# Four-layer mixer block on eight cores: the router's vectors in the last gate chunk, down weights centred ahead of the state, no swapped projections, calls and banks laid out anew

## The chip, the cores and the metric

The kernel runs on the 8 cores of one Trainium2 chip. Each core takes one batch element of 1024 tokens by 128 channels and computes all four layers for it; the cores exchange nothing. The time is the device time of the slowest core, in microseconds (us), from one launch. Everything is in float32, or in the chip's rounded form of it (fp32r) for the expert weights.

## The reference, cut to what matters

Each of four layers adds a normalized result to the residual: `x = x + LN(layer(LN(x)))`.

```
q, k, v = split(LN(x) @ w_qkv.T); q, k = rope(q), rope(k)          # 16 heads of 8 channels
phi(t)  = exp(t @ sorf_features - |t|^2 / 2)                        # 32 features a head
out     = (phi(q) @ (phi(k).T @ v)) / (phi(q) @ sum phi(k)) @ w_out.T
layer 2: sigmoid(mix_r @ W_r) * (relu(mix_k @ W_k)^2 @ W_v), mix = mu * x + (1 - mu) * x_prev
layer 3: h_t = sigmoid(u_t Wl + bl) * h_(t-1) + u_t Wb;  y = h Wc + u * Dp
layer 4: scores = softmax(x @ gate_w.T); the two highest of 8 experts, renormalized, times 2.5
         y = sum_e w_e * (silu(x @ wg_e) * (x @ wu_e)) @ wd_e + shared expert
```

The sine part of the rotation needs, for each channel, the value of its neighbour in the pair. `|t|^2` is not changed by the rotation.

## The kernel before, in words

The 1024 tokens are 8 tiles of 128 (`NT`). Layer 1 (the functions `a_...`) works on two halves of four tiles (`a` = 0, 1); layers 2 and 3 (`b_...`, `c_...`) and the router (`r_...`) on four pairs of tiles (`c` = 0 to 3); the experts (`x_...`) on three blocks `XBLOCKS` of 256, 512 and 256 tokens. All calls of each engine stand in one hand-written list (the `@block` functions at the end), and an engine works its list strictly in order. Eight PSUM banks are dealt out by the tables `BANK_A` and `BANK`; `take` makes TensorE wait until the last reader of a bank is done.

Layer 1: `a_transpose_pe` and `a_xt_act` bring the normalized x into channel-major form. `a_linear_pe` projects queries or keys, `a_swapped_pe` projects them a second time with the rows of the weights exchanged in pairs. `a_squares_act` squares the swapped projection on ACT (L544), `a_cos_dve` (L551) and `a_sin_dve` (L559) multiply the two projections by cosines and sines, and `a_rope_dve` (L565) adds the products into `lsq`. `a_keys_pe` (L582) and `a_queries_pe` (L642) then multiply two parts, the rotated values and the squares, by `feat`, in groups of 32 channels that run side by side in the array. `feat` is laid out from a loaded pattern (`halves`, 256 KB) and the products of `sorf_scales_dve` (L436). ACT takes the exponentials (L590, L649). `a_state_pe` (L603, L607) sums keys by values, `a_state_mask_dve` (L614) masks the state, `a_state_transpose_pe` turns it, `a_state_dve` copies it. `a_heads_pe` (L665) applies it to the queries and `a_divide_dve` (L673, L676) divides.

Layers 2 and 3 alternate short steps on all engines. Norms are done in part by `ln_in` (L387), `ln_add` (L395), `ln_cov` (L332 and following) and on POOL by `ln_root` (L379).

The expert weights are kept as a high and a low fp32r part: `split_hi_act` (L483) and `split_lo_pool` (L489), four quarters of each of gate and up. `x_hidden_pe` makes one chunk of 128 hidden columns from three products (L990, L991, L993), `x_silu_act` (L999), `x_product_dve` (L1007) and `x_weigh_pool` (L1016, routed chunks alone) follow, and `x_down_pe` (L1029) adds the chunk to y. There are 14 chunks (`NJ`), the last (number 13) with 96 columns, visited in `ORDER`: the three of the shared expert first. Hidden banks are three, in rotation. `x_y_act` (L1035) copies y, and `x_transpose_pe` (L1043) turns it back with a product by the centring matrix, which takes the mean off. The router's logits are six small products a pair of tiles in `r_logits_pe` (L888, L889, L891), from `gate_hi` and `gate_lo`, which `router_weights_dve` makes. `keep_clock_pe` (L280) issues two products of zeros that nothing reads; eleven such calls stand in the list.

`centre_outputs_dve` (L447 to L451) takes the mean off two weight matrices; it waits for `mats`.

## Time and profile before

| what | value |
|---|---|
| median of 3 runs (lowest, highest) | 159.48 us (158.94, 160.05) |
| span of the profiled execution, slowest core (core 1) | 140.3 us |
| spans of the 8 cores | 139.5 to 140.3 us |
| mean granted TensorE clock, per core | 0.989 to 1.000 |
| busy: PE, weight loads, DVE, ACT, POOL | 129.5, 95.2, 89.5, 64.4, 83.6 us |
| of the span, before the first hidden chunk / experts / tail | 60.87 / 73.58 / 5.85 us |

The span runs from the first to the last instruction that the profiler saw on a core. The profile gives no other time of its own execution: beside the median of the runs it leaves 159.48 - 140.3 = 19.2 us around the span, and changes below are made in the span and carried to the median one to one. A busy PE is a modelled figure, since matmuls are pipelined.

### The profile page before, as it was taken

The numbers are of one execution on the slowest core, as the hardware profiler recorded it, in microseconds if no ns is written. First come the engines' busy times: TensorE is split into PE (matmuls) and PEld (weight loads), VectorE is DVE, ScalarE is ACT, GpSimd is POOL, SyncE is SP. The second block draws the span as 40 slices with busy tenths as digits, with TensorE's granted clock in tenths as the row PEclk, the third lists the DMA queues.
The fourth block names the chain that finished last, engine by engine and source line by source line (L and its number), as shares of the span: only waits on it lengthen the run. The fifth ranks groups of instructions, "written<-read, shape, count | busy, mean of one in ns | idle before, by whom it ended". The sixth has DMA issues, their size and how long they took to land.

```text
span 140.3 us, 2768 instructions; the slowest of 8 cores (139.5 to 140.3 us)
## 1 busy us (share of the span) xinstructions
PE 129.5 (92%) x960; PEld 95.2 (68%) x960; DVE 89.5 (64%) x310; ACT 64.4 (46%) x193; POOL 83.6 (60%) x123
## 2 busy tenths in 40 slices
PE   6999799999979879899999999999999999999950
PEld 2346299654346738699999887867676677899930
DVE  2466991059979997979977637881938535742331
ACT  4013449960663665486576322335172423454320
POOL 0615600483583598746499697806889775239761
PEclk9999999999999999999999999999999999999999
DMA  6699991000000000000000000000000001000012
GB/s 85 172 253 390 312 311 46 5 0 2 5 0 7 2 0 0 0 0 2 5 0 0 0 0 5 0 0 2 0 0 2 0 5 37 0 0 0 0 37 75
DMA packets 2717, 6.17 MB, mean 44 GB/s; under 512 B 272, under 2 KB 1296, under 8 KB 2704
## 3 DMA queue, kind: packets, MB, share of 16 engines
q1 hardware_dynamic: 2704, 6.01, 14.7%
q8 instruction: 7, 0.11, 0.3%
q14 instruction: 6, 0.05, 0.1%
HBM read 5.49 MB, written 0.52 MB: 43 GB/s over the span
## 4 chain that ended last, share of the span: by engine, by line
PE 68%; DVE 13%; ACT 5%; DMA 5%; issue 3%; POOL 2%; SPq 1%; POOLq 1%; DVEq 0%; ACTq 0%
PE bank L1029 17%; PE bank L990 10%; PE bank L993 9%; PE bank L991 9%; DMA xres<-x 5%; PE bank L582 3%; PE bank L642 3%; DVE den L673 2%; ACT qphi L649 2%; PE bank L665 2%; DVE xres L395 2%; PE bank L1043 1%; PE bank L842 1%; PE bank L603 1%; PE bank L607 1%
## 5 line engine op out<-in xcount | busy, mean ns | idle before, releaser
L1016 POOL TENSOR_TENSOR kphi<-kphi,wu_st 128x256 f32<-128x256 f32 (+1 forms) x33 | 29.6, 921 | 12.5 <-ACT wu_st L956 10.0
L1007 DVE TENSOR_TENSOR kphi<-bank,wg_st 128x256 f32<-128x256 f32 (+3 forms) x42 | 21.2, 510 | 17.4 <-PE bank L993 9.7
L999 ACT ACTIVATE wg_st<-bank 128x256 f32<-128x256 f32 (+3 forms) x42 | 19.0, 455 | 25.5 <-PE bank L993 22.5
L1029 PE MATMUL bank<-kphi,wd_sb 128*128 128x256 f32 (+3 forms) x84 | 29.7, 450 | 0.0
L990 PE MATMUL bank<-xh,wu_lo 128*128 128x256 f32 (+3 forms) x42 | 18.3, 435 | 0.0
L990 PE MATMUL bank<-xh,wg_lo 128*128 128x256 f32 (+3 forms) x42 | 17.7, 422 | 0.0
L1029 PEld LDWEIGHTS bank<-kphi,wd_sb 128*128 128x128 f32 (+1 forms) x84 | 14.4, 189 | 2.1 <-issue 0.5
L910 POOL TENSOR_TENSOR ew<-euler,ew 128x16 f32<-128x16 f32 x4 | 11.6, 2908 | 4.4 <-DVE ew L903 4.4
L993 PE MATMUL bank<-xl,wg_hi 128*128 128x256 f32 (+3 forms) x42 | 13.5, 321 | 0.0
L991 PE MATMUL bank<-xh,wg_hi 128*128 128x256 f32 (+3 forms) x42 | 13.4, 319 | 0.0
L991 PE MATMUL bank<-xh,wu_hi 128*128 128x256 f32 (+3 forms) x42 | 13.4, 319 | 0.0
L993 PE MATMUL bank<-xl,wu_hi 128*128 128x256 f32 (+3 forms) x42 | 13.4, 319 | 0.0
L323 ACT ACTIVATE yb<-bank 128x128 f32<-128x128 f32 x24 | 6.4, 278 | 9.4 <-PE bank L685 4.1
L489 POOL TENSOR_TENSOR wg_lo<-wg_st,wg_hi 128x440 fp32r<-128x440 f32 x4 | 4.4, 1118 | 9.5 <-ACT wg_hi L483 9.5
L991 PEld LDWEIGHTS bank<-xh,wu_hi 128*128 128x128 f32 (+1 forms) x42 | 7.9, 187 | 2.0 <-issue 1.5
L990 PEld LDWEIGHTS bank<-xh,wu_lo 128*128 128x128 f32 (+1 forms) x42 | 7.9, 187 | 1.9 <-issue 1.2
L990 PEld LDWEIGHTS bank<-xh,wg_lo 128*128 128x128 f32 (+1 forms) x42 | 7.9, 187 | 1.8 <-issue 0.7
L991 PEld LDWEIGHTS bank<-xh,wg_hi 128*128 128x128 f32 (+1 forms) x42 | 7.9, 187 | 1.6 <-issue 1.2
L993 PEld LDWEIGHTS bank<-xl,wg_hi 128*128 128x128 f32 (+1 forms) x42 | 7.8, 186 | 0.7
L993 PEld LDWEIGHTS bank<-xl,wu_hi 128*128 128x128 f32 (+1 forms) x42 | 7.8, 186 | 0.7
L673 DVE RECIPROCAL den<-bank 128x256 f32<-128x256 f32 x4 | 7.0, 1748 | 0.1
L280 PE MATMUL bank<-zeros 128*128 128x512 bf16 x22 | 6.3, 402 | 0.2 <-DVE xta L676 0.2
(183 smaller groups left out, 287.1 us busy)
## 6 DMA issues: line engine op xcount, KB each, us to landing
cos_sin<-rope SPq DMA_DIRECT2D x2, 512.0 KB, 8.6
wd_sb<-wd SPq DMA_DIRECT2D x1, 896.0 KB, 15.1
wg_st<-wg SPq DMA_DIRECT2D x1, 880.0 KB, 11.3
wu_st<-wu SPq DMA_DIRECT2D x1, 880.0 KB, 13.7
xres<-x SPq DMA_DIRECT2D x4, 128.0 KB, 4.5
out<-xres SPq DMA_DIRECT2D x4, 128.0 KB, 1.7
wqkv_sb<-wqkv SPq DMA_DIRECT2D x1, 320.0 KB, 6.7
mats_sb<-mats SPq DMA_DIRECT2D x1, 320.0 KB, 9.1
```

Of the source, the lines that this page charges most:

```text
L280: pe.matmul(banks[k][:, :], zeros[:, 0:P], zeros[:, :], start=True, stop=True)
L323: ins = act.activation(yb[:, i, :], y(i), ACT.Square, scale=D ** -0.5, accum_out=ln.mv[:, i, 1:2])
L489: pool.tensor_tensor(lo[:, s], st[:, s], hi[:, s].bitcast(F32), ALU.subtract).then_inc(s_lo[n], 1)
L673: dve.reciprocal(den[:, :], banks[BANK["dn", c]][:, 0:WC]).then_inc(a_den, 1)
L910: pool.tensor_tensor(ew[:, s, :], euler[:, :].rearrange("p (t e) -> p t e", t=TC), ew[:, s, :], ALU.pow).then_inc(r_exp, 1)
L990: pe.matmul(y, lo[:, c], xh[:, x_cols(b)], start=True, stop=False)
L991: pe.matmul(y, hi[:, c], xh[:, x_cols(b)], start=False, stop=False)
L993: pe.matmul(y, hi[:, c], xl[:, x_cols(b)], start=False, stop=True).then_inc(x_u if up else x_g, 1)
L999: act.activation(sil[0:m, n % SIL_RING, 0:x_wide(b)], banks[hidden_bank(b, k, 0)][0:m, 0:x_wide(b)], ACT.Silu).then_inc(x_sil, 1)
L1007: dve.tensor_tensor(gc[0:m, n % GU_RING, 0:x_wide(b)], banks[hidden_bank(b, k, 1)][0:m, 0:x_wide(b)], sil[0:m, n % SIL_RING, 0:x_wide(b)], ...
L1016: pool.tensor_tensor(z, z, cw[:, x_cols(b)], ALU.mult).then_inc(x_gc, 1)
L1029: pe.matmul(banks[Y_BANK][:, 0:x_wide(b)], wd_sb[0:m, j, :], gc[0:m, n % GU_RING, 0:x_wide(b)], start=(k == 0), stop=(k == NJ - 1)).then_i ...
```

## The change

- The swapped projections and the rope sum are gone. The features have three parts, `SQ`, `COS` and `SIN`: squares of the plain projection, its product with cosines, and its product with sines. `sorf_middle_dve`, `sorf_second_pe` and `sorf_scales_dve` make a second, pairwise exchanged set of features, by which the sine part is multiplied. `a_keys_pe` and `a_queries_pe` are called once for each part. ACT fills the square features itself (`own_halves_act`). Cosine and sine both wait for the square, since all three read one bank.
- The load of `halves` is gone and `wqkv` has three matrices instead of five.
- The router's 8 vectors stand behind the 96 columns of the last gate chunk, which is now first in `ORDER`. Its chunk has 104 rows, ACT copies the last 8 to `lgt`, and `r_logits_pe` turns them, two products a pair of tiles. `router_weights_dve` and its split are gone.
- `centre_down_dve` takes the mean over the output channels off the down weights on DVE, in two halves, ahead of `a_state_mask_dve`. `x_transpose_pe` becomes a plain transpose.
- The lists of calls and the bank tables are laid out anew. The number of `keep_clock_pe` calls stays eleven: two ahead of the projections instead of four, none between the first two `a_heads_pe` calls instead of two, and nine instead of five from there to the experts. `centre_outputs_dve` stands ahead of the first sines. DVE has `r_need`, `c_add(0)`, `r_in(0)` and `r_lo(0)` ahead of `c_in(1)`, and `b_ystats(2)` behind `r_in(0)`. PE has `b_key(3)`, `c_transpose(1)`, `c_in(1)` and `c_skip(1)` behind the first hidden chunk. POOL has six of its eight splits and the mix weights ahead of `a_yroot(0)`, and `r_exp(1)`, `r_exp(2)` one after the other behind `c_root(3)`. ACT has `c_xt(1)` and `b_relu(3)` behind the first SiLU. `silu_table_act` is gone.

```diff
-ORDER = list(range(JE, NJ)) + list(range(JE))
+ORDER = [NJ - 1] + list(range(JE, NJ - 1)) + list(range(JE))
...
+        sorf_a, sorf_b = sb("sorf_a", [PP, H, DH]), sb("sorf_b", [PP, 2, P])
+        sorf_c = sb("sorf_c", [P, 2, M])
+        feat = sb("feat", [P, 3, P])
...
+        lgt = sb("lgt", [P, L])
...
+        parts = sb("parts", [P, 2, 3, L])
...
+            dve.tensor_tensor(feat[:, 0:2, :].rearrange("p t (h m) -> p t h m", h=GH),
+                              sorf_c[:, :, :].unsqueeze(2).broadcast_to([P, 2, GH, M]),
+                              cst[:, C_OWN:C_OWN + GH].unsqueeze(1).unsqueeze(3).broadcast_to([P, 2, GH, M]),
+                              ALU.mult).then_inc(s_sorf_v, 1)
+
+        def own_halves_act(act):
+
+            act.wait_ge(l_cst, 16)
+            act.activation(feat[:, SQ, :].rearrange("p (h m) -> p h m", h=GH),
+                           cst[:, C_OWN:C_OWN + GH].unsqueeze(2).broadcast_to([P, GH, M]), ACT.Copy,
+                           scale=-0.5 * PP * PP).then_inc(s_half_own, 1)
...
+        SPLIT_ORDER = (3, 0, 1, 2)
+
+        def split_cols(n, q):
+            return slice(q * SPLIT, (q + 1) * SPLIT + (E if n == 0 and q == 3 else 0))
...
-            take(pe, k, a_cos[w], a + 1)
+            take(pe, k, a_sin[w], a + 1)
             pe.matmul(banks[k][:, :], wqkv_sb[:, W_LIN[w], :], block_a(xta, a), start=True, stop=True).then_inc(a_lin[w], 1)
-
-        def a_swapped_pe(pe, a, w):
...
+            act.activation(block_a(parts[:, w, SQ, :], a), banks[BANK_A["lin", a, w]][:, :], ACT.Square).then_inc(a_sq[w], 1)
...
-        def a_rope_dve(dve, a, w):
-            dve.wait_ge(a_cos[w], a + 1)
-            dve.wait_ge(a_sin[w], a + 1)
-            dve.tensor_tensor(block_a(lsq[:, w, 0, :], a), rot[:, w, :], swp[:, w, :], ALU.add).then_inc(a_rope[w], 1)
+            dve.tensor_tensor(block_a(parts[:, w, COS, :], a), banks[BANK_A["lin", a, w]][:, :],
+                              block_a(cos_sin[:, 0, :], a), ALU.mult).then_inc(a_cos[w], 1)
+
+        def a_sin_dve(dve, a, w):
+
+            dve.wait_ge(a_sq[w], a + 1)
+            after(dve, l_rope[a], 16)
+            dve.tensor_tensor(block_a(parts[:, w, SIN, :], a), banks[BANK_A["lin", a, w]][:, :],
+                              block_a(cos_sin[:, 1, :], a), ALU.mult).then_inc(a_sin[w], 1)
...
+        def part_ready(pe, a, w, part):
+
+            if part == SQ:
+                after(pe, s_half_own, 1)
+                after(pe, a_sq[w], a + 1)
+            else:
+                after(pe, s_sorf_v, 4)
+                after(pe, (a_cos if part == COS else a_sin)[w], a + 1)
+
+        def a_keys_pe(pe, a, part):
+
+            part_ready(pe, a, KEYS, part)
+            if part == SQ:
+                for g in range(NG):
+                    take(pe, BANK["kf", a, g], a_ke, NG * a + g + 1)
             for q, i in enumerate(tiles_a(a)):
-                for part in range(2):
-                    for g in range(NG):
-                        r, k, f = slice(g * GR, (g + 1) * GR), g // 2, g % 2
-                        ins = pe.matmul(tile(banks[BANK["kf", a, g]], q), tile(lsq[r, KEYS, part, :], i),
-                                        feat[r, k if part == 0 else 1 - k, f * P:(f + 1) * P],
-                                        start=(part == 0), stop=(part == 1))
-                        if part == 1 and q == TA - 1:
-                            ins.then_inc(a_kf, 1)
+                for g in range(NG):
+                    r = slice(g * GR, (g + 1) * GR)
+                    ins = pe.matmul(tile(banks[BANK["kf", a, g]], q), tile(parts[r, KEYS, part, :], i), feat[r, part, :],
+                                    start=(part == SQ and q == 0), stop=(part == SIN), skip_group_check=True)
+                    if part == SIN and q == TA - 1:
+                        ins.then_inc(a_kf, 1)
...
+        def a_queries_pe(pe, a, part):
+
+            part_ready(pe, a, QUERIES, part)
+            if part == SQ:
+                for g in range(NG):
+                    take(pe, BANK["qf", a, g], a_qe, NG * a + g + 1)
             for g in range(NG):
-                take(pe, BANK["qf", a, g], a_qe, NG * a + g + 1)
-            for part in range(2):
-                for g in range(NG):
-                    r, k, f = slice(g * GR, (g + 1) * GR), g // 2, g % 2
-                    ins = pe.matmul(banks[BANK["qf", a, g]][:, :], feat[r, k if part == 0 else 1 - k, f * P:(f + 1) * P],
-                                    block_a(lsq[r, QUERIES, part, :], a), start=(part == 0), stop=(part == 1))
-                    if part == 1:
-                        ins.then_inc(a_qf, 1)
+                r = slice(g * GR, (g + 1) * GR)
+                ins = pe.matmul(banks[BANK["qf", a, g]][:, :], feat[r, part, :], block_a(parts[r, QUERIES, part, :], a),
+                                start=(part == SQ), stop=(part == SIN), skip_group_check=True)
+                if part == SIN:
+                    ins.then_inc(a_qf, 1)
...
-                pe.matmul(lg, tile(xh, i), gate_lo[:, :], start=True, stop=False)
-                pe.matmul(lg, tile(xh, i), gate_hi[:, :], start=False, stop=False)
-                after(pe, r_lo, c + 1)
-                ins = pe.matmul(lg, tile(xl, i), gate_hi[:, :], start=False, stop=True)
+                ins = pe.matmul(banks[k][:, q * E:(q + 1) * E], tile(lgt, i)[LAST:LAST + E, :], ident[LAST:LAST + E, LAST:LAST + E],
+                                start=True, stop=True)
...
-            after(pe, s_lo[up], 4)
+            after(pe, s_lo[up], 1 + max(SPLIT_ORDER.index(q // SPLIT) for q in (j * P, j * P + m - 1)))
...
+            if not up and j == NJ - 1:
+                m, c = m + E, slice(j * P, j * P + m + E)
...
+            if ORDER[k] == NJ - 1:
+                act.activation(lgt[m:m + E, x_cols(b)], banks[hidden_bank(b, k, 0)][m:m + E, 0:x_wide(b)],
+                               ACT.Copy).then_inc(x_lg, 1)
+            after(act, s_lo[0], len(SPLIT_ORDER))
...
+        def centre_down_dve(dve, h):
+
+            s = slice(h * NJ // 2, (h + 1) * NJ // 2)
+            after(dve, l_down, 16)
+            dve.tensor_reduce(wd_mean[:, s], wd_sb[:, s, :], AXIS.X, ALU.add).then_inc(s_down, 1)
+            dve.wait_ge(s_down, 3 * h + 1)
+            dve.tensor_scalar(wd_mean[:, s], wd_mean[:, s], 1.0 / D, None, ALU.mult).then_inc(s_down, 1)
+            dve.wait_ge(s_down, 3 * h + 2)
+            dve.tensor_tensor(wd_sb[:, s, :], wd_sb[:, s, :], wd_mean[:, s].unsqueeze(2).broadcast_to([P, NJ // 2, D]),
+                              ALU.subtract).then_inc(s_down, 1)
...
-            after(pe, l_down, 16)
+            after(pe, s_down, 3 * (2 * j // NJ) + 3)
...
-                ins = pe.matmul(tile(banks[k], q), tile(yt, q), cst[:, C_CEN:C_CEN + P], start=True, stop=True)
+                ins = pe.transpose(tile(banks[k], q), tile(yt, q), ident)
...
-            sp.dma_start(feat[:, :, :], halves).then_inc(l_feat, 16)
```


The lists, where the steps of the prediction touch them (DVE up to the state, then PE after it):

```diff
+            a_cos_dve(dve, 0, KEYS)
+            sorf_scales_dve(dve)
+            centre_outputs_dve(dve)
+            a_sin_dve(dve, 0, KEYS)
+            a_cos_dve(dve, 0, QUERIES)
+            a_cos_dve(dve, 1, KEYS)
+            a_sin_dve(dve, 1, KEYS)
+            a_sin_dve(dve, 0, QUERIES)
+            centre_down_dve(dve, 0)
+            centre_down_dve(dve, 1)
             a_state_mask_dve(dve)
             a_state_dve(dve)
+            a_cos_dve(dve, 1, QUERIES)
+            a_sin_dve(dve, 1, QUERIES)
...
+            a_linear_pe(pe, 1, QUERIES)
             a_state_transpose_pe(pe)
             a_heads_pe(pe, 0)
-            keep_clock_pe(pe, 9)
-            keep_clock_pe(pe, 7)
             a_heads_pe(pe, 1)
+            a_queries_pe(pe, 1, SQ)
+            a_queries_pe(pe, 1, COS)
             a_out_pe(pe, 0)
+            a_queries_pe(pe, 1, SIN)
             keep_clock_pe(pe, 8)
```

## Rows read from the trace of the kernel before

**Rows 1.** Windows: us, busy PE, PEld, DVE, ACT, POOL (x), PEclk, DMA share, GB/s

```profile
0.00:60.87 60.87, 55.26 (x538) 34.14 (x539) 42.84 (x143) 30.30 (x86) 30.19 (x58) 1.00 0.32 92
60.87:134.45 73.58, 73.54 (x421) 60.55 (x419) 44.80 (x162) 33.09 (x104) 51.55 (x61) 1.00 0.01 3
```

**Rows 2.** Chain that ended last: start us, us, what; up to the state

```profile
15.67 1.10 DVE lsq L565
...
17.52 2.07 PE bank L582 x64
...
24.76 1.93 PE bank L642 x16
...
28.57 1.07 PE bank L530 x2
```

**Rows 3.** Chain that ended last, second queries and last stage

```profile
36.87 2.05 ACT qphi L649 x4
...
60.23 0.44 PE bank L809 x2
...
62.28 0.11 PE bank L889
...
121.90 0.89 PE bank L1043 x8
```

**Rows 4.** Timeline of DVE, first projections to the second divide

```profile
14.46 1.17 DVE L436 TENSOR_TENSOR feat<-sorf_c,cst 64x256 f32<-64x256 f32 x2
...
18.60 0.69 DVE L565 TENSOR_TENSOR lsq<-rot,swp 128x512 f32<-128x512 f32 x1
...
19.81 0.41 DVE L447 TENSOR_REDUCE proj_mean<-mats_sb 128x2 f32<-128x256 f32 x1
...
28.64 0.42 DVE L614 TENSOR_TENSOR stm<-bank,cst 128x256 f32<-128x256 f32 x1 [7.15 <-PE bank L607]
...
31.70 1.76 DVE L673 RECIPROCAL den<-bank 128x256 f32<-128x256 f32 x1
```

**Rows 5.** DMA: GB/s in 40 slices of 3.5 us; issues, KB each, us to landing

```profile
GB/s 85 172 253 390 312 311 46 5 0 2 5 0 7 2 0 0 0 0 2 5 0 0 0 0 5 0 0 2 0 0 2 0 5 37 0 0 0 0 37 75
...
wd_sb<-wd SPq DMA_DIRECT2D x1, 896.0 KB, 15.1
...
feat<-halves SPq DMA_DIRECT2D x1, 256.0 KB, 8.3
```

**Rows 6.** Timeline of POOL, 14 to 31 us

```profile
14.59 0.77 POOL L465 TENSOR_TENSOR mix_now<-mats_sb,cst 128x256 f32<-128x256 f32 x1 [1.74 <-DMA mats_sb<-mats]
15.43 0.79 POOL L468 TENSOR_TENSOR mix_prev<-mats_sb,mix_now 128x256 f32<-128x256 f32 x1
...
26.61 2.21 POOL L489 TENSOR_TENSOR wg_lo<-wg_st,wg_hi 128x440 fp32r<-128x440 f32 x2 [9.49 <-ACT wg_hi L483]
```

**Rows 7.** Timeline of SP, the issue of the down weights

```profile
8.05 0.64 SPq L1146 DMA_DIRECT2D wd_sb<-wd  x1
```

**Rows 8.** Timeline of DVE, 106 to 110 us

```profile
106.70 2.51 DVE L387 TENSOR_SCALAR xn<-xres,in_c_mv,in_r_r 128x128 f32<-128x128 f32 x2 [0.65 <-POOL in_r_r L379]
```

**Rows 9.** Timeline of POOL, 106 to 110 us

```profile
106.58 2.54 POOL L1016 TENSOR_TENSOR kphi<-kphi,wu_st 128x512 f32<-128x512 f32 x2
```

**Rows 10.** Timeline of DVE, the run-up to the last stage

```profile
55.99 0.35 DVE L332 SCALAR_TENSOR_TENSOR xn<-xres,in_c_mv,bank 128x128 f32<-128x128 f32 x1 [0.43 <-ACT yb L323]
...
59.25 0.60 DVE L387 TENSOR_SCALAR xn<-xres,in_c_mv,in_r_r 128x128 f32<-128x128 f32 x2
```

**Rows 11.** Timeline of POOL, the router's first exponential

```profile
64.30 2.92 POOL L910 TENSOR_TENSOR ew<-euler,ew 128x16 f32<-128x16 f32 x1 [1.17 <-DVE ew L903]
```

**Rows 12.** Timeline of DVE, the end of the router's first search

```profile
69.23 0.48 DVE L942 TENSOR_SCALAR cexp<-mk,low 128x128 f32<-128x128 f32 x2
```

**Rows 13.** Core 3 after its last matmul: busy us, granted clock (PEclk)

```profile
135.50:136.50 1.00, 0.00 (x0) 0.00 (x0) 0.00 (x0) 0.00 (x0) 0.89 (x2) 0.98 0.44 152
136.50:137.50 1.00, 0.00 (x0) 0.00 (x0) 0.61 (x2) 0.00 (x0) 0.04 (x1) 0.50 0.14 47
```

More of the change, by code:

```diff
@@ L104, in rows, with build @@
     return P if j < NJ - 1 else LAST
-def build(nc, x, consts, wqkv, halves, rope, mats, wg, wu, wd, out):
+def build(nc, x, consts, wqkv, rope, mats, wg, wu, wd, out):
     ctx = ExitStack()
@@ L521, in a_linear_pe @@
             after(pe, a_xt, a + 1)
-            take(pe, k, a_cos[w], a + 1)
+            take(pe, k, a_sin[w], a + 1)
             pe.matmul(banks[k][:, :], wqkv_sb[:, W_LIN[w], :], block_a(xta, a), start=True, stop=True).then_inc(a_lin[w], 1)
-        def a_swapped_pe(pe, a, w):
-            k = BANK_A["swap", a, w]
-            after(pe, l_qkv, 16)
-            after(pe, a_xt, a + 1)
-            take(pe, k, a_sin[w], a + 1)
-            pe.matmul(banks[k][:, :], wqkv_sb[:, W_SWAP[w], :], block_a(xta, a), start=True, stop=True).then_inc(a_swap[w], 1)
         def a_values_pe(pe, a):
@@ L955, in r_weights_act @@
             act.wait_ge(r_ct, c + 1)
+            after(act, s_lo[1], len(SPLIT_ORDER))
             act.activation(block_c(cw, c), banks[BANK["cw", c]][:, 0:WC], ACT.Copy).then_inc(r_cw, 1)
@@ L1732, in _ @@
             x_product_dve(dve, 2, 9)
+            x_add_dve(dve, 1)
             x_product_dve(dve, 2, 10)
             x_product_dve(dve, 2, 11)
+            x_add_dve(dve, 2)
             x_product_dve(dve, 2, 12)
             x_product_dve(dve, 2, 13)
[L1737 to L1738 removed]
             x_add_dve(dve, 3)
[L1742 to L1752 removed]
 def constants():
@@ L1764, in constants @@
     c[0:PP, C_HAD:C_HAD + PP] = had
-    c[:, C_OWN:C_OWN + HH] = own_head() / float(PP * PP)
-    c[:, C_SM:C_SM + GH] = (((ch[:, None] % GR) // DH) == np.arange(GH)[None, :]) / float(M)
+    own = ((ch[:, None] % GR) // DH) == np.arange(GH)[None, :]
+    c[:, C_OWN:C_OWN + GH] = own / float(PP * PP)
+    c[:, C_SM:C_SM + GH] = own / float(M)
     return c
@@ L1776, in rope_tables @@
     pair = (ch % DH) // 2
-    sign = np.where(ch % 2 == 0, -1.0, 1.0)[:, None]
+    sign = np.where(ch % 2 == 0, 1.0, -1.0)[:, None]
     return np.stack([np.cos(ang)[:, pair].T, np.sin(ang)[:, pair].T * sign], axis=1).astype(np.float32)
@@ L1802 @@
             constants(),
-            signs[:, 0, 0:DH].reshape(P, 1),
+            np.stack([signs[:, 0, 0:DH].reshape(P), signs[:, 0, 0:DH].reshape(P)[other]], axis=1),
             np.broadcast_to(scales.reshape(H, 1, M), (H, DH, M)).reshape(P, M),
@@ L1808 @@
             rows_of(np.asarray(L1_attn_bl).reshape(NS, 1)),
-            np.asarray(L1_attn_Wl).T, np.asarray(L1_attn_Wb).T, np.zeros((D, P - 2 * NS), np.float32), np.asarray(L1_ffn_gate_w).T], axis=1),
-        "wqkv": np.stack([q, q[other], k, k[other], v]).transpose(2, 0, 1),
-        "halves": square_features(),
+            np.asarray(L1_attn_Wl).T, np.asarray(L1_attn_Wb).T, np.zeros((D, P - 2 * NS), np.float32)], axis=1),
+        "wqkv": np.stack([q, k, v]).transpose(2, 0, 1),
         "rope": rope_tables(),
```

515 lines of the change are left out of this document (233 added, 282 removed), and 30 rows, old and new, of the table BANK.

## The prediction

> **What bounds the kernel now.** I read the busy times by stage first, then the chain that ended last, then the timelines of the engines around each edit. From 60.87 to 134.45 us TensorE is busy 73.54 of 73.58 us [rows 1]: the experts end when PE's work ends, and only less work on PE, an earlier start or a new hole changes that. Ahead of it PE is busy 55.26 of 60.87 us, part of it with products of zeros, and the chain passes through DVE, ACT and POOL as well [rows 2, 3]. So there are three terms: when the experts start, how much PE work lies in their stretch, and the tail of 5.85 us.
>
> **Projections, keys, state.** The swapped projections leave PE, the rope sums leave DVE (1.10 us on the chain [rows 2], 0.69 us elsewhere [rows 4]). Keys and queries go from two parts to three: 64 products took 2.07 us for keys, 16 took 1.93 us for queries [rows 2], so each of the four calls takes 3.0 us, 1.0 more. The loads ahead of the large weights lose 256 KB of `halves` [rows 5] and two of five 64 KB matrices of `wqkv`, 384 KB; at 390 to 312 GB/s [rows 5] all behind them land 1.0 to 1.2 us earlier, x itself (behind `wqkv` alone) about 0.4. `mats` landed at 14.55 us, where POOL's wait for it ended [rows 6], so now at 13.5. The old first cosine or sine product began 1.5 us ahead of the features of 14.46 [rows 4], at 13.0; the new one at 12.5. Behind it on DVE stand features 0.85, `centre_outputs_dve` 1.05 (`mats` has landed by then; each us of waiting here would cost a us), and five more such products at 0.6: 12.5 + 0.6 + 0.85 + 1.05 + 3.0 = 18.0. The bank 7 of the second keys is read last by the last of these. So from 18.05 PE does keys 3.0, queries 3.0 and eight tiles of state 3.9 (the last four took 28.57 - 26.69 = 1.88 us [rows 2], the first come in slower): state ready at 27.95, against 28.57.
>
> **Centring the down weights.** It stands on DVE ahead of the state mask, so the mask, and behind it transposes, heads and divides, queue behind it. Its cover is the 7.15 us for which DVE idled ahead of the mask [rows 4]. The weights were issued at 8.05 us and landed 15.1 us later [rows 5, 7], at 23.15; 1.05 us earlier is 22.1. Each half is a reduction over 896 numbers, a small product and a subtraction over 896. 256 numbers reduced in 0.41 us, 512 added in 0.69 us [rows 4]; at the slope of about 1 ns a number these grow to 1.07 and 1.09, with the small one 2.3 us a half. Undisturbed it is done at 26.8 and costs nothing; that is one end.
> The other end is contention. The sum of two SBUF tensors took 1.10 us beside POOL's product of 15.43 us, and the two feature products 1.17 us beside that of 14.59 us [rows 2, 4, 6]. At 106 us two DVE operations that elsewhere take 0.60 us together took 2.51 us, and ended with two POOL products of 2.54 us [rows 8 to 10]: DVE waited until POOL's operation was over. POOL now has its splits (1.1 us each [rows 6]) in just this place; ACT can give it the first two behind the second keys' first exponentials, from 22.7 us. Then: reduction to 23.15; small product held to 23.9 by the first split; subtraction held to 25.0 by the second, done 26.1; reduction to 27.2; small product held to 27.85 by the third split; subtraction held to 28.55 by the mixing product of 0.77 us [rows 6], done 29.65. With a fresh split in front of each of the four it would be 31.1. I take 29.65, by the nearest rows, and keep 26.8 and 31.1 for the range. The mask thus comes 1.7 us behind the state.
> The Trainium skill, in SBUF — State Buffer, Who interferes with whom, says that a DVE instruction with two SBUF inputs or in a 2-port mode and a GpSimd instruction that reads SBUF block one another for the whole instruction, and that a reduction never takes part; for the sum the trace agrees, 1.10 against 0.69 us.
>
> **From the mask to the second queries.** Mask 0.4, transposes and copy 0.85, cosine and sine of the second queries 1.2, two divides at 2.15 (the reciprocal alone 1.76 [rows 4]): 29.65 + 6.75 = 36.4. PE does the heads from 30.95 and has the last part of the second queries done at 36.45; their four exponentials (2.05 [rows 3]) end at 38.5 instead of 38.92. Gain so far 0.4 us. The calls of zeros taken from between the heads are worth nothing: PE waits there anyway.
>
> **Layers 2 and 3.** DVE is nearly full. Ahead of `r_in(0)`, at 59.25 us [rows 10], its list loses `c_in(1)`, 0.55 us at the same form's rate [rows 10], and `b_ystats(2)`, 0.7: 1.25 us. `r_cov(0)` had waited 0.43 us for ACT's squares [rows 10]; `c_in(0)`, `a_add(3)` and `c_scan(0)` come earlier, which closes 0.3 of it. Against that, nothing fills DVE's wait for POOL's root ahead of `r_need(0)`, but POOL does this root ahead of `c_root(1)` now: 0.1. So `r_in(0)` starts 0.4 + 1.25 + 0.3 - 0.1 = 1.85 us earlier, and with `c_in(1)` and `c_skip(1)` no longer in front of the first hidden chunk on PE, the experts start 1.95 us earlier, at 58.9. Four more calls of zeros (0.43 us each) stand here than before, 1.7 us, where `b_key(3)` and three others, 1.97 us, left.
>
> **Inside the experts' stretch.** Added to PE: `b_key(3)`, four products of 256 columns, 0.87; `c_in(1)` 0.44 [rows 3]; `c_skip(1)` 0.44; `c_transpose(1)` 0.22: 1.97 us. Removed: 24 logit products become 8 of two passes, at 0.11 us a pass [rows 3] 0.9 us; the products that turn y, eight passes in 0.89 us for the large block [rows 3], become one-pass transposes, 0.44 + 0.22 for two blocks. No row shows a product of 8 rows; 0 and 0.22 us a pass bound the logits' term at a gain of 2.7 and a loss of 0.9, and 0.11 is the pitch of every small product here. Net +0.4 us. ACT gets three copies, about 1.4 us, and has room [rows 1].
> What is late next is the router. Its exponential ran 64.30 to 67.22 us, the search behind it ended at 69.65 [rows 11, 12], 8.8 us after the start of the experts. Now the logits wait for the first chunk, ACT's copy and `b_key(3)`, and their scores stand behind `c_in(2)` on DVE: exponential from 4.1 to 7.0 us after the start, search to 9.4. PE comes to it at 9.6, by adding up its list. For block 1 both exponentials (2.9 each) now run one after the other behind `c_root(3)` and end near 31 us after the start; the search, `c_scan(3)` and one product behind them are done 0.8 us before PE needs the bank. Both margins are positive, so I book nothing.
>
> **Tail.** The last transposes save 0.22 us, but `x_mean(3)` (0.6 us) now stands between them and the squares on ACT: 0.1 gained.
>
> **The sum.** 1.95 - 0.4 + 0.1 = 1.65 us off the span of 140.3, which makes 138.65; with the 19.2 us around it that is 157.85, **157.8 us**, 1.0% faster. A measurement of this kernel can tell about 1% from no change.
>
> **Rivals.** *No contention.* The centring ends at 26.8, the mask waits for the state at 27.95, and the queries come 1.5 us earlier still: 156.3. For it: POOL's splits hang on ACT's exponentials and may miss DVE. Against: rows 2, 4, 6, 8, 9.
> *The hole moves into the experts.* The margins of 0.2 and 0.8 us are thin; a slip of 1.2 us at one of them, or half of it at both, gives 158.4 to 159.4. For it: the lists are new and the old stretch has no hole to close [rows 1].
> *The clock falls at the state.* Between 27.95 and the heads at 30.95 PE has 0.9 us of projection and two transposes, and no products of zeros. Core 3 shows PE idle from 135.5 us, a granted clock of 0.98 to 136.5 and of 0.50 from then [rows 13]: the lower level, 1.2 GHz, came within two us of idleness, while other cores show a mean of 1.000 over the whole span. If one core falls, the 5.5 us of dense products to the second queries take up to 11; about 2.1 us of that hides behind DVE's divides, 3.4 are lost: 161.2, slower. It decides from 1.65 us of loss on, about a third of that stretch at the lower level.
>
> **How the numbers follow.** Forecast 0.45 with its own range 157.0 to 158.6, no contention 0.2, hole 0.22, clock 0.09, a larger gain 0.04. Half of the forecast is beyond 1% (157.9): faster 0.24 + 0.2 + 0.04 = 0.48. Slower by over 1% is the clock alone, 0.09. Within 1%: 0.43. With no contention's 156.3 as the low end, less 0.2 for the DMA's bounds, and past the holes above, 156.1 to 159.9 leaves out the clock, the larger gain and a few of the rest.
>
> **What would show it.** The centring's small products and subtractions ending with POOL's splits, done near 29.6; heads at 31; the first hidden chunk near 58.9; PE full for 74 us behind it. It is wrong if the mask waits for PE, if PE waits in the experts' stretch for a bank or the router, or if a granted clock of 0.5 stands between 28 and 40 us.

## The result: 11% faster, by a clock that no term of the sum held

The kernel after took 142.55, 157.68, 142.69 and 158.41 us, the kernel before 158.94, 160.05, 159.48 and 158.70 us. The ratio is 0.894, with a 95% interval of 0.890 to 0.898; it sets the two runs of after near 142.6 us against runs of before that are all near 159. My forecast was 0.990 and my range began at 156.1 us. The two other runs of after lie inside that range, for a reason that I had not foreseen either.

In some executions pairs of cores (0 and 1, 2 and 3, and so on) run most of the program at a granted clock of 0.81, which makes a core's span 156 to 157 us instead of 140, and a run is as long as its slowest core. The rows that I had read of before came from an execution in which no pair did so; by their times, all its timed runs were of the other kind.

The cores of the profiled execution of after, span and mean granted clock:

```profile
core 0: 138.8 us, clock 0.992
core 1: 138.0 us, clock 1.000
core 2: 139.0 us, clock 0.989
core 3: 139.1 us, clock 0.990
core 4: 139.2 us, clock 0.992
core 5: 140.7 us, clock 0.979
core 6: 140.0 us, clock 0.978
core 7: 137.6 us, clock 0.989
```

This execution took 142.55 us: 1.85 us lie around the slowest core's span. All recorded runs of both kernels and of every variant show 1.7 to 1.9 us there, so the 19.2 us that I had put around the span of before are not around it at all. Spans of before were 139.5 to 140.3 us in the execution that I read; the median core gains 0.8 us (139.85 to 139.05), the slowest loses 0.4.

Windows of after, core 1, ahead of and inside the experts' stretch (columns as in [rows 1]):

```profile
0.00:57.59 57.59, 52.62 (x601) 34.60 (x601) 43.55 (x139) 29.68 (x84) 30.27 (x57) 1.00 0.32 90
57.59:132.47 74.88, 74.84 (x416) 60.77 (x416) 46.46 (x171) 34.49 (x106) 53.02 (x65) 1.00 0.02 6
```

PE is full again behind the start [rows 1]; the stretch is 1.3 us longer, and on this core it starts 3.3 us earlier. Over the cores the first hidden chunk stands at 57.3 to 60.3 us, median 58.65; before, 60.05 to 60.9.

The chain that ended last on core 1 of after, up to the first logits, against [rows 2, 3]:

```profile
4.81 8.48 DMA mats_sb<-mats
14.32 0.68 DVE parts L557
...
21.55 2.69 PE bank L639 x22
27.87 1.05 PE bank L530 x2
29.66 1.93 PE bank L656 x32
...
35.28 2.05 ACT qphi L646 x4
...
60.12 0.54 PE bank L877 x4
```

On this core `mats` has landed at 13.3 (forecast 13.5), the state is ready at 27.87 (27.95), and the second queries' exponentials end at 37.3 instead of 38.9. The logits of a small block take 0.54 us.

The kernel before, run again: one execution's spans and clocks, then windows of its cores 2 and 0, the granted clock being the third number from the end.

```profile
core 0: 140.0 us, clock 0.994
core 1: 141.1 us, clock 0.994
core 2: 156.4 us, clock 0.827
core 3: 156.5 us, clock 0.827
core 4: 140.0 us, clock 0.997
```

```profile
12.00:13.00 1.00, 1.00 (x6) 0.45 (x5) 0.70 (x3) 0.00 (x0) 0.60 (x2) 1.00 0.94 336
13.00:14.00 1.00, 1.00 (x4) 0.35 (x4) 1.00 (x2) 0.68 (x2) 0.00 (x0) 0.89 1.10 410
14.00:15.00 1.00, 1.00 (x3) 0.55 (x3) 0.95 (x4) 0.41 (x1) 0.00 (x0) 0.81 1.04 397
...
60.00:130.00 70.00, 69.97 (x334) 56.51 (x333) 41.52 (x154) 28.55 (x86) 42.42 (x52) 0.81 0.00 1
```

```profile
13.00:14.00 1.00, 1.00 (x7) 0.61 (x5) 0.97 (x4) 0.38 (x1) 0.00 (x0) 1.00 1.08 326
14.00:15.00 1.00, 1.00 (x4) 0.49 (x3) 0.95 (x3) 0.70 (x2) 0.43 (x1) 1.00 0.85 289
...
60.00:130.00 70.00, 70.00 (x402) 57.65 (x402) 43.20 (x163) 32.34 (x100) 48.22 (x56) 1.00 0.01 3
```

Both are the same program on the same inputs in shape. On core 2 the clock steps down inside 13 to 14 us, in the middle of the first projections, and never comes back: 70 us of experts at 0.81. Core 0 has the same work and keeps 1.00. That step, 16 us of span, is what the change mostly removed.

### The profile page after: what moved, and what is told of

The parts are those of the page before. It is cut to its first block, busy times and chain, and to the rows that moved or that the text cites. A ratio compares the mean times of both kernels' runs of the same rounds, so it can differ in the third digit from the quotient of the medians.

```text
span 140.7 us, 2886 instructions; the slowest of 8 cores (137.6 to 140.7 us)
## 1 busy us (share of the span) xinstructions
PE 129.7 (92%) x1018; PEld 96.3 (68%) x1018; DVE 91.0 (65%) x311; ACT 65.8 (47%) x196; POOL 83.0 (59%) x123
## 4 chain that ended last, share of the span: by engine, by line
PE 82%; DVE 5%; ACT 4%; DMA 4%; issue 2%; POOL 1%; POOLq 1%; SPq 0%; DVEq 0%; ACTq 0%
PE bank L1034 17%; PE bank L980 10%; PE bank L983 9%; PE bank L981 9%; PE bank L582 5%; PE bank L639 4%; DMA xres<-x 4%; PE bank L530 3%; PE bank L656 3%; PE bank L399 2%; PE bank L277 2%; PE bank L877 1%; ACT qphi L646 1%; PE bank L538 1%; PE bank L602 1%
## 5 line engine op out<-in xcount | busy, mean ns | idle before, releaser
L980 PE MATMUL bank<-xh,wg_lo 128*128 128x256 f32 (+3 forms) x42 | 18.2, 433 | 0.1
L980 PE MATMUL bank<-xh,wu_lo 128*128 128x256 f32 (+3 forms) x42 | 16.9, 403 | 0.0
L983 PE MATMUL bank<-xl,wg_hi 128*128 128x256 f32 (+3 forms) x42 | 13.5, 321 | 0.0
L496 POOL TENSOR_TENSOR wu_lo<-wu_st,wu_hi 128x440 fp32r<-128x440 f32 x4 | 4.5, 1123 | 13.0 <-ACT wu_hi L489 13.0
L582 PE MATMUL bank<-feat,parts 32*128 32x128 f32 x192 | 6.7, 278 | 0.5 <-issue 0.5
L582 PEld LDWEIGHTS bank<-feat,parts 32*128 32x128 f32 x192 | 5.9, 186 | 1.8 <-issue 1.6
```

What stands on the lines that cost most here:

```text
L496: pool.tensor_tensor(lo[:, s], st[:, s], hi[:, s].bitcast(F32), ALU.subtract).then_inc(s_lo[n], 1)
L582: ins = pe.matmul(tile(banks[BANK["kf", a, g]], q), tile(parts[r, KEYS, part, :], i), feat[r, part, :], start=(part == SQ and q == 0), sto ...
L980: pe.matmul(y, lo[:, c], xh[:, x_cols(b)], start=True, stop=False)
L983: pe.matmul(y, hi[:, c], xl[:, x_cols(b)], start=False, stop=True).then_inc(x_u if up else x_g, 1)
```

## Experiments

I count pairs of cores whose mean clock was under 0.9, four to a run; "down" means such a pair. The runs were made on four chips (A to D). Pairs of one run are not independent, so the runs count too: on chip A each of the 25 runs of before had a pair down, on chip B each of its 18.

| chip | before, pairs down | variants, pairs down | median of the runs with no pair down, us |
|---|---|---|---|
| A | 54 of 100 (two copies) | few_zeros 35 of 52; after 0 of 24; after_zeros 1 of 24 | after 141.82; after_zeros 141.91 |
| B | 36 of 72 | swap32 0 of 16; gaps 0 of 16; gap1 16 of 32; after_double 12 of 24; after_loads 9 of 16; after_load256 12 of 32; after_gaps, after_gap1 0 of 24 each | swap32 143.3; gaps 143.4; after_gaps 142.2; after_gap1 142.4 |
| C | 10 of 28 | after_load128 2 of 16; after_loads_gaps 0 of 16; centre_on_pe 3 of 16; centre_late 5 of 20 | before 142.8; after_load128 142.9; after_loads_gaps 144.5; centre_on_pe 142.3; centre_late 147.1 |
| D | 1 of 92 | gap3_place, splits_later 0 of 48 each | before 142.55; gap3_place 143.1; splits_later 141.3 |

The runs of after shown at the top add 4 of 16; their chip is not known. After itself was timed on chip A and there, and on neither B, C nor D.

**before_again, after_again.** No edit.

> The kernel before, unchanged, timed against itself. Theory A (the four runs of before near 159.5 us were disturbed ones, while its profiled execution of 140.3 us was not): among these runs some lie near 142 us, which is 140.3 us of span plus the 1.9 us that the undisturbed run of after shows around its own span, and the others near 158 to 160. Rival B (the kernel before is a 159 us kernel, with 19.2 us around its span): all runs are within 0.5 of 159.5 us, and none is near 142.

> The changed kernel, unchanged, timed again. Theory A: undisturbed runs at 141.5 to 143 us, disturbed ones at 157 to 159; against undisturbed runs of before the ratio is 0.99 to 1.01. Rival B: the ratio against before stays 0.89 to 0.90 whichever runs are taken.

Neither theory held as written. All 25 runs of before on this chip were at 158.2 to 159.3 us, with one to four pairs down in each, while the six of after took 141.2 to 144.2 us with none; ratio 0.890 (0.886 to 0.895), again of runs with no pair down to runs with one or more. So the spans are of one kind (140 on a core that keeps its clock), and the kernels differ in how often a pair loses it.

**after_zeros.** Two more calls ahead of the first transposes, one ahead of the second.

```diff
+            keep_clock_pe(pe, 1)
+            keep_clock_pe(pe, 1)
             keep_clock_pe(pe, 1)
             a_transpose_pe(pe, 0)
```

> The changed kernel with three more calls of zeros on TensorE, two ahead of the first transposes and one ahead of the second, about 1.3 us of products. Theory (the fall of the granted clock to 0.50 on core 5 from 8.8 to 12 us and on core 6 from 14.3 to 17.5 us, and with it the 1.6 us by which core 5 ends behind the median core, comes from TensorE's idle time ahead of these transposes): no core shows a granted clock below 0.9 before 20 us, the slowest core's span is 138.5 to 139.7 us instead of 140.7, ratio to the changed kernel 0.987 to 0.995. Rival (late x alone makes core 5 slow, the clock only goes with it): spans as before within 0.3 us and core 5 still last at 140.5; or the calls stand on the path and all cores are 0.4 to 1.3 us longer.

In the profile of after, core 5 had been partly idle ahead of its transposes (0.35 to 0.44 us busy of each us) and ran at 0.50 from 9 to 12:

```profile
7.00:8.00 1.00, 0.44 (x2) 0.20 (x2) 0.51 (x3) 0.00 (x0) 0.80 (x2) 1.00 1.17 354
8.00:9.00 1.00, 0.43 (x2) 0.34 (x2) 0.83 (x5) 0.00 (x0) 0.47 (x2) 0.82 0.93 211
9.00:12.00 3.00, 3.00 (x8) 1.42 (x8) 2.38 (x14) 0.60 (x1) 1.76 (x5) 0.50 1.01 287
```

With the calls no core shows this before 20 us, as expected, and seven cores end within 0.5 us of one another (138.6 to 139.1); but the span of the slowest core was 141.5 us and the time is not better than after's. Core 0 fell to 0.50 in another place, the one of my third rival:

```profile
29.00:31.00 2.00, 0.60 (x3) 0.20 (x2) 1.47 (x3) 1.06 (x2) 2.00 (x2) 1.00 0.00 0
31.00:32.00 1.00, 0.80 (x12) 0.48 (x16) 1.00 (x3) 0.00 (x0) 1.00 (x2) 0.71 0.00 0
32.00:34.00 2.00, 2.00 (x24) 0.96 (x20) 2.00 (x2) 0.00 (x0) 2.00 (x3) 0.50 0.00 0
```

PE was busy 0.60 of 2 us between the state and the heads, because the mask was late. From the mask to the first hidden chunk this core needed 31.0 us. The cores of after whose mask was held by the centring in the same way needed 29.35 us: the fall costs 1.6 us, where I had priced 3.4.

**before_few_zeros.** Without `keep_clock_pe(pe, 0)` and `keep_clock_pe(pe, 2)`.

> The kernel before without two of its three calls of zeros ahead of the first transposes. Theory: on the cores on which x lands late TensorE is idle for 1 to 2 us and the granted clock falls to 0.50 there as it does on cores 5 and 6 of the changed kernel; these cores end 1.5 to 2.5 us later, span of the slowest 141.5 to 142.8. Rival (the zeros do nothing, the clock falls for another reason in the changed kernel): granted clock 1.00 everywhere before 20 us and spans of 139.5 to 140.3 as before.

158.7 us, ratio 0.999 (0.995 to 1.004), all runs with pairs down. PE's idle time there was up to 1.6 us and no clock of 0.50 followed; the pairs went down as often as ever. The early zeros are neither the cause nor the cure of the step to 0.81.

**before_swap32, before_gaps.** The first cuts the swapped products to 32 rows (the output is another); the second adds three calls of two zero products.

```diff
-            pe.matmul(banks[k][:, :], wqkv_sb[:, W_SWAP[w], :], block_a(xta, a), ...
+            pe.matmul(banks[k][:, :], wqkv_sb[0:32, W_SWAP[w], :], block_a(xta, a)[0:32, :], ...
```

```diff
+            zeros_between_pe(pe)
             a_linear_pe(pe, 0, KEYS)
+            zeros_between_pe(pe)
             a_swapped_pe(pe, 0, QUERIES)
             a_transpose_pe(pe, 1)
             a_linear_pe(pe, 0, QUERIES)
+            zeros_between_pe(pe)
             a_swapped_pe(pe, 1, KEYS)
```

> The kernel before; its swapped projections contract 32 rows in place of 128 (same columns, same instructions, same order; their result, and so the kernel's, is another). The runs so far: every one of 29 runs of before has at least one pair of cores whose granted clock steps to 0.81 near 13.5 us and stays there (span 156 us, time 158 to 160); of 16 runs of the changed kernel three. Theory C (the step comes from the long stretch of projections that use all 128 rows, 9 to 16 us, which the change shortens): most pairs now stay at 1.00, at least one run in two is at 141.5 to 142.5 us. Rival D (it is the loads or the time since TensorE's start, whatever TensorE multiplies): every run again 158 to 160, about half of the pairs at 0.81.

> The kernel before with three calls of products of zeros (two products of 512 columns each, some 0.45 us a call) put between the first projections, no work taken away. Theory C: the stretch is broken by products that switch little, so fewer pairs fall to 0.81; undisturbed runs at 142 to 143 us appear. Rival D: every run at 158.5 to 160.5, the stretch only 1.3 us longer, and about half of the pairs at 0.81.

Both cure the kernel before outright: 143.3 and 143.4 us against 158.6 beside them. Core 2 of before_gaps, PE's timeline, then the granted clock in two windows:

```profile
9.92 1.10 PE L534 MATMUL bank<-xta,wqkv_sb 128*128 128x512 f32 x2
10.86 1.05 PE L542 MATMUL bank<-wqkv_sb,xta 128*128 128x128 f32 x8
11.75 0.59 PE L284 MATMUL bank<-zeros 128*128 128x512 bf16 x2
12.18 1.02 PE L527 MATMUL bank<-xta,wqkv_sb 128*128 128x512 f32 x2
13.04 0.59 PE L284 MATMUL bank<-zeros 128*128 128x512 bf16 x2
```

```profile
14.00:18.00 4.00, 3.95 (x17) 1.76 (x20) 2.69 (x7) 1.68 (x3) 0.95 (x2) 1.00 1.02 326
...
60.00:130.00 70.00, 69.38 (x396) 56.73 (x395) 44.60 (x172) 32.53 (x101) 47.66 (x56) 1.00 0.01 3
```

PE is as busy as before, and 1.3 us of products were added; what fell is the share of them that works with all rows on real numbers. 15 us are saved by 1.3 us of zeros. The calls also shift the later projections against the loads by up to 1.3 us; the 32-row variant keeps every product, its columns and its place, and cures as well.

**after_double, after_loads.** The first issues three projections twice, the second restores 384 KB of loads.

```diff
+            if (a, w) != (1, QUERIES):
+                pe.matmul(banks[k][:, :], wqkv_sb[:, W_LIN[w], :], block_a(xta, a), start=True, stop=True)
```

```diff
             sp.dma_start(wqkv_sb[:, :, :], wqkv).then_inc(l_qkv, 16)
+            sp.dma_start(spare[:, 0:256], wg[:, 0:256]).then_inc(l_spare, 16)
...
             load_rope(0)
+            sp.dma_start(spare[:, 256:768], wg[:, 256:768]).then_inc(l_spare, 16)
             load_rope(1)
```

> The changed kernel with three of its four projections (both of the first block, the keys of the second) issued twice into the same bank: the full-row work that the change took off TensorE is back, 2.6 us of it, and everything else is as changed. Theory C: the step to 0.81 near 13.5 us is back in nearly every run: 159 to 161 us; cores that do not fall have spans of 139.5 to 141.5. Rival E (another part of the change cured it: loads, order of calls, fewer zeros): runs at 142 to 144 us, few pairs at 0.81.

> The changed kernel with the 384 KB of loads restored that the change dropped (128 KB behind the projections' weights, 256 KB between the two halves of the rope tables, from other data, into a tile that nobody reads). Theory C: granted clock as in the changed kernel, 142 to 143 us, with the later loads about 1 us later and the span of an undisturbed core 0 to 1 us longer. Rival D in its form with the loads as cause: most runs at 158 to 160 us.

With each of them the step is back: 160.3 us (12 of 24 pairs) and 159.3 us (9 of 16), one pair or more in all ten runs. I had expected that of the projections alone. Plain after was not run on this chip; elsewhere it had a pair down in 2 of 10 runs, and the two forms of it with zeros, which ran here, in 0 of 12. after_loads, core 0; the granted clock falls while the loads run at their fastest:

```profile
12.50:13.00 0.50, 0.50 (x6) 0.46 (x6) 0.50 (x2) 0.50 (x2) 0.00 (x0) 1.00 1.09 417
13.00:13.50 0.50, 0.50 (x8) 0.31 (x10) 0.50 (x3) 0.24 (x2) 0.00 (x0) 0.86 1.09 443
13.50:14.00 0.50, 0.50 (x20) 0.50 (x24) 0.47 (x2) 0.50 (x1) 0.00 (x0) 0.81 1.07 366
```

**after_load128, after_load256, after_loads_gaps.** One of the two loads each, and both with the three calls of zeros.

> The changed kernel with only the 128 KB restored behind the projections' weights, ahead of the second half of x. Theory G (what counts is what lies beside the first projections: the load ahead of the second half of x): the step to 0.81 is back in most runs, 158 to 160 us. Rival H (the 256 KB between the rope tables, which moves while the clock falls, is the part that counts): granted clock as in the changed kernel, runs at 141.5 to 143 us.

> The changed kernel with only the 256 KB restored between the rope tables. Theory H (loads that move while the projections run are part of what makes the clock fall): 5 or more of 24 pairs at 0.81, most runs at 158 to 160. Rival (only both loads together, through the later start of the projections, do it): as the changed kernel with the 128 KB, one or two pairs at most, runs near 142.5.

> The changed kernel with the 384 KB of loads restored, which alone put 9 of 16 pairs of cores at a granted clock of 0.81, and three calls of products of zeros between its first projections (the form that took before from 69 of 128 pairs to none of 16). Theory F (the step needs both the unbroken row of full-row float products and what the loads add beside them; breaking the row cures it whatever the loads are): no or one pair at 0.81, runs of 142.5 to 144.5 us. Rival (the loads alone decide in this kernel): about half of the pairs at 0.81, every run 158 to 161.

The 256 KB between the rope tables, in place of the old `halves`, are enough: 12 of 32 pairs, eight of eight runs at 157.5 to 160.3. The 128 KB put down 2 of 16, but on chip C, so that the two loads are not weighed against each other on one chip. With breaks between the projections the loads do no harm to the clock (0 of 16) and cost their own microsecond or two, 144.5 us; this was also on chip C, where before fell less.

**before_gap1, before_gap3_place.** One call, or three at one place, behind the third product of the first block.

> The kernel before with one such call, behind the third of its products of the first block, so that 2.9 us of unbroken full-row products stand ahead of it and 5 us behind it. If what counts is the unbroken row itself, the row behind the call is as long as the one that fell, and most runs stay at 158 to 160 us, the step now later than 13.5 us by the call's 0.45 us. If any break or any shift of 0.45 us against the rest of the program is enough, no pair falls and the runs are at 142.8 to 143.3.

> The kernel before with three calls of products of zeros (1.3 us) at one place, behind the third of its products of the first block. Theory J (the amount of full-row work in the first 4 to 5 us of projections counts): no pair or hardly any falls near 13.5 us, runs at 142.8 to 144 us. Theory K (a long unbroken row counts, wherever it stands): the row of 5 us behind the calls brings the step, at 15 to 16 us now, and most runs are at 158 to 160 us.

One call changes nothing, 16 of 32 pairs and 159.05 us, and the step came at 13.0 to 14.0 us, not later than without the call. Three at one place gave 0 of 48 and 143.1 us, but on a chip where before itself falls in 1 pair of 92, so this tells nothing between the two theories; it only prices the three calls (1.0033 of before, 1.0019 to 1.0047).

**after_gaps, after_gap1.** The changed kernel with three or with one call of zeros.

> The changed kernel with three calls of products of zeros between its first projections. Theory F: no pair at 0.81 in any run; undisturbed runs 0.3 to 1.2 us above those of the changed kernel (142.05): 142.3 to 143.3 us. Rival: the pairs of the changed kernel that fell (5 of 64) had another cause, and one pair in ten falls here too.

> The changed kernel with one such call, between the values and the queries' projection of the first block. Theory F: one break in a row of 4 us is enough, no pair at 0.81, runs of 141.5 to 142.7 us, the best of all kernels so far in the median of all its runs. Rival: one is too little and a pair falls now and then (a run near 158).

No pair of 48 down, beside 21 of 44 for before, at 142.2 and 142.4 us: no dearer than after within what can be told across two chips. The median core is at 139.7 us with three calls and at 138.9 with one, beside 138.75. That it is safer than after is likely (after and after_zeros had 5 of 64) and not shown.

**centre_on_pe, centre_late.** No centring on DVE and y turned by the matrix product; and the centring behind the first two divides.

```diff
-            centre_down_dve(dve, 0)
-            centre_down_dve(dve, 1)
             a_state_mask_dve(dve)
...
             a_divide_dve(dve, 1)
+            centre_down_dve(dve, 0)
+            centre_down_dve(dve, 1)
```

> The changed kernel with the down weights not centred on VectorE and y turned by the product with the centring matrix, as the kernel before did it: 6.5 us less work on VectorE, eight two-pass products in place of eight transposes. My forecast had the centring hold the state mask 1.7 us behind the state. If that held, this kernel's heads start 1.7 us earlier and its span is 1 us shorter. Rival (the trace of after read so: centring is done 0.5 us ahead of the state and wholly covered, its contention is paid by the pool engine): mask and heads within 0.2 us of after's, span of the median core 0.3 to 0.9 us longer for the slower turning of y (0.22 us a small block, 0.44 a large one), undisturbed runs at 142 to 143 us, few pairs at 0.81.

> The changed kernel with the centring moved behind the first two divides of the heads. If the 7 us of VectorE's idle time ahead of the state mask are what makes the centring free, then here its 6.5 us stand in the list that bounds layers 2 and 3: the state mask and the heads as in after, the first hidden chunk 4 to 6.5 us later, span of the median core 143 to 145.5 us, runs 145 to 148. Rival (VectorE has room after the divides too): within 1 us of after.

Without the centring the mask comes at 28.3 us (median core) instead of 29.0 to 29.15 and the first hidden chunk at 57.95 instead of 58.5 to 58.65: it costs 0.7 to 0.85 us at the mask and 0.55 to 0.7 at the first hidden chunk, between my two cases. Without it the experts' stretch is 1.1 us longer, and y is ready 0.5 us later. So by these traces the centring pays, by half a microsecond; they come from different chips, and the times (142.3 and 142.05 us) can't tell it. Behind the divides it costs 5 us (63.6, run 147.13), part of it because PE then waits 4 us (38.1 to 42.2 on core 3) and the granted clock falls to 0.50. centre_late, core 3:

```profile
39.00:40.00 1.00, 0.00 (x0) 0.00 (x0) 0.97 (x2) 0.00 (x0) 0.00 (x0) 0.76 0.00 0
40.00:46.00 6.00, 3.84 (x16) 2.11 (x17) 5.06 (x18) 1.15 (x5) 2.44 (x6) 0.50 0.01 1
```

**splits_later.** after_gap1 with ACT's copies for the splits behind the exponentials of the second keys.

> The changed kernel with one call of zeros between its first projections (142.4 us, no pair of 24 at 0.81), and the copies that feed the splits on the pool engine moved on the scalar engine behind the exponentials of the second keys, some 1 us later or more. Theory: the pool's splits then begin behind the centring's first small product, no core's state mask waits for the centring, the second keys' exponentials and with them the state come up to 1 us earlier: median first hidden chunk 57.3 to 58.2 us instead of 58.6, runs 141.0 to 142.0 us. Rival: the splits meet the second half of the centring instead, and the mask is late on as many cores as before; 142 to 143 us.

141.34 us, 0.9925 of before (0.9896 to 0.9955), on the chip where before keeps its clock, and the lowest median of all (after itself was not run on this chip). The time is as expected, the mechanism is not: three of eight masks were still held, and the median first chunk stands at 58.6.

## Why the prediction was wrong, by its steps

**The step that failed** is "with the 19.2 us around it": that the execution's own time stands to the runs as a fixed sum. Its parts are 1.8 us around the span and 17 us of a granted clock of 0.81 that the rows of before did not show, since they came from the one kind of execution and the 159.48 us from the other. Everything in the sum was worked out at a clock of 1.00 and then added to a time that was not. Where kernels are compared at the same clock the sum has the right sign and about the right size, in part by luck, as the steps below show. With every pair at its full clock, 24 runs of before have a median of 142.6 us and eight of after 142.05, 0.4% less; with pairs down it is 158.1 to 160.05 against 157.7 and 158.4. The median core went from 140.1 to 138.75 us in those runs, 1.35 less, where the sum said 1.65; but the cores are now 2.3 us apart instead of 1.5, and the slowest sets the time. These runs of before are from chips C and D and those of after from others. On chip A itself the cores that kept their clock can be compared: 140.1 us for before (90 cores), 138.6 for after (48), 1.5 less.

What the forecast lacked is a rival by which the removed projections and loads change the clock of whole pairs. The Trainium skill states the rule in TensorE: Matmul & The Clock Gate, Part 1: The HAM clock gate: a peak-current limit takes a die to 13/16 of the clock once three of its cores run dense products, holds it while the load lasts, and isn't tripped by operands of zeros. The level (0.81), the hold (60 to 130 us) and the zeros agree with the rows above. That a whole die goes does not: cores 2 and 3 went down while 0 and 1 of their die stayed at 1.00. Nor is dense work on all cores enough here: in the profiled execution of after all eight cores run 75 us of experts without a step, and on chip D hardly anything fell. Current was measured in no run; that it is the cause is the page's account, and what these runs show is what brings the step and what prevents it.

**Projections, keys, state.** Right on core 1, 13.3 and 27.87, but by errors that cancel and by the choice of the core. There VectorE is through at 17.4 instead of 18.0, the keys and queries then take PE 6.5 us instead of 6.0, and `centre_outputs_dve` does wait for `mats`, by 0.4 us. Core 1 was the latest of before at the mask (28.64) and is the second earliest of after (27.94). In the median core the mask starts at 28.35 in before, at 28.3 in centre_on_pe, and at 28.8 on the ten cores of the two traces of after on which it waits for PE: of the 0.6 us booked, none is seen there.

**Centring.** Both of my ends are real, on different cores. DVE and POOL of core 3 of after, then DVE of core 1:

```profile
21.99 1.09 DVE L1016 TENSOR_REDUCE wd_mean<-wd_sb 128x7 f32<-128x896 f32 x1 [4.58 <-DMA wd_sb<-wd]
23.11 0.94 DVE L1018 TENSOR_SCALAR wd_mean<-wd_mean 128x7 f32<-128x7 f32 x1
24.08 2.01 DVE L1020 TENSOR_TENSOR wd_sb<-wd_sb,wd_mean 128x896 f32<-128x896 f32 x1
...
27.12 0.78 DVE L1018 TENSOR_SCALAR wd_mean<-wd_mean 128x7 f32<-128x7 f32 x1
27.94 1.46 DVE L1020 TENSOR_TENSOR wd_sb<-wd_sb,wd_mean 128x896 f32<-128x896 f32 x1
29.32 0.41 DVE L613 TENSOR_TENSOR stm<-bank,cst 128x256 f32<-128x256 f32 x1
```

```profile
22.91 1.11 POOL L496 TENSOR_TENSOR wu_lo<-wu_st,wu_hi 128x440 fp32r<-128x440 f32 x1 [11.12 <-ACT wu_hi L489]
23.98 1.16 POOL L496 TENSOR_TENSOR wg_lo<-wg_st,wg_hi 128x448 fp32r<-128x448 f32 x1
```

```profile
22.84 0.17 DVE L1018 TENSOR_SCALAR wd_mean<-wd_mean 128x7 f32<-128x7 f32 x1
23.04 1.09 DVE L1020 TENSOR_TENSOR wd_sb<-wd_sb,wd_mean 128x896 f32<-128x896 f32 x1
...
27.94 0.42 DVE L613 TENSOR_TENSOR stm<-bank,cst 128x256 f32<-128x256 f32 x1 [0.54 <-PE bank L606]
```

On core 3 the split had begun 0.2 us ahead of the small product, which waited for its end (0.94 instead of 0.17); the subtraction too was held; the mask came at 29.32 with no idle time ahead of it, where I had said 29.65, the heads at 30.7 (30.95) and the exponentials' end at 38.4 (38.5). On core 1 the split came after the small product, POOL was the one to wait (its first split took 2.01 us), and the mask waited for PE. Over the 16 cores of the two traces of after, the mask is held by the centring on 6 and waits for PE on 10, though on some of the 10 a subtraction was held too. The reductions took 1.07 to 1.09 us on every core, whatever POOL did.

**Layers 2 and 3.** The experts start at 58.9 by the forecast, at 58.65 and 58.5 in the median of the two traces. From the mask to the first hidden chunk every core of before takes 32.1 to 32.2 us; after takes 29.65 where the mask waited for PE and 29.35 where it was held, 2.5 to 2.8 less, where the forecast had 3.0 less. That the start is right all the same comes from a mask 0.7 us later than before's in the median core, where I had 1.0.

**Experts' stretch.** 1.3 us longer, not 0.4. From start to start, the four added steps take 2.0 us as booked, the turning of y gives back 0.76 (booked 0.66; 0.7 in centre_on_pe). The logits give 0.3 instead of 0.9: before, the six products of a small block took 0.59 us, from 62.11 to 62.70 in the rows below (core 1 of before), now 0.54. Some 0.4 more went to hidden and down products, which I can't place. No hole opened: the second rival is out. Its price did not follow from its margins either: 1.2 us less 0.2 or 0.8 makes 158.3 to 158.9.

```profile
62.11 0.17 PE L888 MATMUL bank<-gate_lo,xh 128*128 128x8 f32 x1
...
62.70 0.36 PE L990 MATMUL bank<-xh,wu_lo 128*128 128x256 f32 x1
```

**Tail.** 5.53 us on core 1, 5.85 before: 0.3 gained, 0.1 booked.

**The clock rival.** I had put it at the state and on one core. It came there on one core of after_zeros, for 1.6 us, and ahead of the transposes on core 5 and, at 14.5 to 17.5 us, on core 6 of after, which ended 1.6 and 0.9 us behind the median core or so. It is one thing that spreads the cores, not the only one: in the profiled execution of after_again no core falls to 0.50 before the experts, and they are still 2.1 us apart (138.1 to 140.2), the last two being cores whose mask was held to 30.2 and 30.3 us.

**What stays open.** The recorded steps to 0.81 came some 4 to 5 us after the core's first projection. Less full-row work there prevents them, and adding loads beside it brings them; whether the loads count by themselves or by shifting the cores against each other is not told apart, nor why one chip is nearly free of it.

## What to carry to other kernels

Ahead of any sum, hold the profiled execution against the timed runs: if they differ by much more than the 1.8 us seen around every span here, then the trace and the time are of different kinds, and the first question is what would turn one into the other. A dense row of full-row float products on all cores while large loads run is worth a trial with breaks: 1.3 us of zeros between them took the kernel before from 159 to 143 us on one chip. One call of the three did nothing there, and on a chip that keeps its clock three calls at one place cost 0.3%. Count pairs of cores, and on more than one chip: the changed kernel stands at 0.89 of before on one, and its near copy splits_later at 0.99 on another.

## What the runs showed of the hardware

- A granted clock of 0.81 (1.95 GHz, between the levels of 1.2 and 2.4) began at 12.0 to 14.3 us, in both cores of a pair within a microsecond, and lasted to the end; no trace shows it start in the 70 us of experts, where PE is as busy. In one run of before, of which there is no trace, a pair had a mean of 0.924 and spans of 147 us: there 0.81 began later or ended earlier.
- Chips differ: before lost at least one pair in 43 of 43 runs on chips A and B, in 5 of 7 on C, in 1 of 23 on D.
- An engine that meets the other's two-operand work waits for its whole operation, and a start 0.2 us earlier or later decides which waits: 0.94 us on DVE on core 3, 0.9 us on POOL on core 1.
